# A recurrent block and two MLPs on eight cores: gate offset as a 128-row tile, constants loaded in two parts, steps on other engines, another order, and 44 idle products

## What was changed

- The tile `gate_pair` and the tile of ones grow from 64 to 128 rows, the rows added to `gate_pair` being zero.
- The 256 KB of constants become two loads, `ident` (128 x 192, identity and swap) and `maps` (128 x 256, waited for by `state_of_offset`), and the loads are issued in another order.
- `swap_parts` (three scalings) leaves `turn_by_chunk` for ScalarE; several of the low parts of weights, `mlp_offset`, `finish` and `halve_offset` go from GpSimd to VectorE; GpSimd adds eps for `x_inner` and `y_inner` itself.
- All five lists are reordered, and eleven `warm` steps of four products each (128 x 128 by 128 x 256, bf16 zeros) are put into TensorE's list: nine before `beta_bias`, one behind it, and one behind `turn_x:0`.
- Semaphores that counted steps in a row become one per step, where the steps are now on two engines.

```diff
-    const_d = din("const", [P, 4, P])
+    ident_d = din("ident", [P, P + K])
+    maps_d = din("maps", [P, 2, P])
...
-        const = sb("const_sb", [P, 4, P])
-        ident, to_real, to_imag, swap = (const[:, k, :] for k in range(4))
+        ident_sb, maps_sb = sb("ident_sb", [P, P + K]), sb("maps_sb", [P, 2, P])
+        ident, swap = ident_sb[:, 0:P], ident_sb[:, K:K + P]
+        to_real, to_imag = (maps_sb[:, k, :] for k in range(2))
...
-        gate_pair, ones_pair = sb("gate_pair", [GATE_ROWS, D], F32R), sb("ones_pair", [GATE_ROWS, P], F32R)
+        gate_pair, ones_pair = sb("gate_pair", [P, D], F32R), sb("ones_pair", [P, P], F32R)
...
         LOADS = in_order("""
-            cols:0 x:0 x:1 past:0 gate_rows:0 win:0 const:0 later_rows:0 past:1 coup:0 x:2 wout:0 x:3
-            win_rows:0 gain_rows:0 w1:0 wgate:0 w2:0""")
+            cols:0 x:0 past:0 coup:0 win:0 x:1 ident:0 past:1 wgate:0 gate_rows:0 win_rows:0 maps:0
+            gain_rows:0 x:2 x:3 wout:0 w1:0 w2:0 later_rows:0""")
         TENSOR = in_order("""
-            beta_bias:0 turn_x:0 turn_spiral:0 turn_spiral:1 turn_spiral:2 beta:0 turn_x:1 past_sum:0
-            spiral_total:0 past_sum:1 turn_spiral:3 beta:1 past_sum:2 past_sum:3 state_of_offset:0 couple:0
-            state:0 gate_product:0 turn_x:2 out:0 beta:2 gate_product:1 turn_x:3 out:1 gate_product:2
-            turn_x1:0 beta:3 gate_product:3 up:0 up:1 up:2 turn_x1:1 out:2 down:0 down:1 up:3 up:4 down:2
-            up:5 down:3 turn_x1:2 up:6 out:3 up:7 down:4 down:5 up:8 up:9 down:6 down:7 up:10 up:11
...
+            warm:0 warm:1 warm:2 warm:3 warm:4 warm:5 warm:6 warm:7 warm:8 beta_bias:0 warm:9 turn_x:0 warm:10
+            turn_spiral:0 beta:0 turn_spiral:1 turn_spiral:2 turn_x:1 turn_spiral:3 past_sum:0 past_sum:1
+            spiral_total:0 past_sum:2 past_sum:3 beta:1 couple:0 state_of_offset:0 state:0 gate_product:0
+            turn_x:2 out:0 gate_product:1 beta:2 turn_x:3 out:1 gate_product:2 turn_x1:0 beta:3 gate_product:3
+            up:0 up:1 up:2 turn_x1:1 out:2 up:3 down:0 down:1 up:4 up:5 down:2 down:3 out:3 up:6 turn_x1:2 up:7
...
         SCALAR = in_order("""
-            decay_tanh:0 half_angle_sine:0 square_sine:0 sine:0 past_sums:0 past_squares:0 move_x:0 norm_x:1
-            scale_spiral:0 scale_spiral:1 move_x:1 scale_spiral:2 scale_spiral:3 high_gate_rows:0
-            centre_rows:0 high_wup:0 copy_wout:0 norm_x:2 gate_tanh:0 move_x:2 high_wdown:0 norm_x:3
-            high_wdown:1 gate_tanh:1 move_x:3 high_wup:1 first_norm:0 first_norm:1 gate_tanh:2 plain_x1:0
-            high_x1:0 norm_x1:1 activate:0 activate:1 activate:2 gate_tanh:3 plain_x1:1 high_x1:1 activate:3
...
+            sine:0 half_angle_sine:0 decay_tanh:0 square_sine:0 past_sums:0 swap_parts:0 move_x:0
+            past_squares:0 norm_x:1 high_gate_rows:0 scale_spiral:0 scale_spiral:1 scale_spiral:2
+            scale_spiral:3 move_x:1 centre_rows:0 norm_x:2 copy_wout:0 gate_tanh:0 move_x:2 norm_x:3
+            high_wup:0 high_wdown:0 high_wup:1 gate_tanh:1 first_norm:0 move_x:3 first_norm:1 gate_tanh:2
+            plain_x1:0 high_x1:0 high_wdown:1 norm_x1:1 activate:0 activate:1 activate:2 plain_x1:1
+            high_x1:1 activate:3 activate:4 activate:5 gate_tanh:3 norm_x1:2 plain_x1:2 high_x1:2 activate:6
...
         VECTOR = in_order("""
-            split_frequency:0 angles:0 angles:1 powers:0 x_variance:0 cosine:0 x_variance:1 norm_first:0
-            spiral:0 x_mean:1 turn_by_chunk:0 turn_by_chunk:1 past_variance:0 offsets:0 past_stats:0
-            past_stats:1 past_variance:1 rotate_in:0 x_variance:2 x_variance:3 offset_share:0 rotate_in:1
-            past_dots:0 x_mean:2 x_mean:3 x_ratio:0 low_gate_rows:0 scan:0 turn_back:0 add_swing:1 scan:1
-            turn_back:1 first_tile:0 first_tile:1 x_ratio:1 rotate_in:2 first_shift:0 first_shift:1
-            first_residual:1 x1_variance:1 low_x1:0 x1_mean:1 add_swing:2 scan:2 turn_back:2 rotate_in:3
-            x_ratio:2 x_ratio:3 low_hidden:1 low_hidden:2 first_residual:2 low_x1:1 x1_variance:2
...
+            split_frequency:0 angles:0 angles:1 x_variance:0 powers:0 cosine:0 norm_first:0 spiral:0
+            chunk_turns:0 x_variance:1 x_ratio:0 turn_by_chunk:0 turn_by_chunk:1 offsets:0 x_mean:1
+            past_stats:0 past_variance:0 past_stats:1 past_variance:1 rotate_in:0 x_variance:2 x_variance:3
+            offset_share:0 x_mean:2 low_gate_rows:0 past_dots:0 rotate_in:1 scan:0 turn_back:0 add_swing:1
+            scan:1 x_mean:3 turn_back:1 first_tile:0 first_tile:1 x_ratio:1 first_shift:0 rotate_in:2
+            first_shift:1 first_residual:1 x1_variance:1 low_x1:0 x_ratio:2 x1_mean:1 scan:2 low_wup:2
+            turn_back:2 rotate_in:3 low_hidden:1 halve_offset:0 low_wdown:0 first_residual:2 low_wdown:2
+            low_x1:1 scan:3 x1_variance:2 turn_back:3 low_hidden:4 dequantise:0 x1_mean:2 x_ratio:3
...
         POOL = in_order("""
-            x_factor:0 x_factor:1 past_factor:0 past_factor:1 add_swing:0 x_inner:0 weight_rows:0 x_factor:2
-            x_factor:3 x_inner:1 x_inner:2 x_inner:3 low_wdown:0 first_factor:0 first_factor:1 low_wup:0
-            low_wup:1 low_wup:2 low_wup:3 x1_factor:1 join_turned:2 low_hidden:0 low_wdown:1 low_wdown:2
...
+            x_factor:0 x_inner:0 x_factor:1 x_inner:1 past_factor:0 past_factor:1 weight_rows:0 add_swing:0
+            x_factor:2 x_factor:3 x_inner:2 first_factor:0 low_wdown:1 first_factor:1 low_wup:0 low_wup:1
+            low_wup:3 x1_factor:1 add_swing:2 join_turned:2 low_hidden:0 low_hidden:2 x_inner:3 add_swing:3
+            low_hidden:3 low_wdown:3 x1_factor:2 join_turned:3 low_hidden:5 x1_factor:3 mlp_offset:0
...
             def inner_factor(variance, st):
                 pool.wait_ge(var_made, VARIANCE[variance])
+                inner_steps[0] += 1
+                nc.gpsimd.tensor_scalar(st.var[:, 1, :], st.mv[:, :, 1], EPS, None, ALU.add).then_inc(inner_added, 1)
+                pool.wait_ge(inner_added, inner_steps[0])
                 nc.gpsimd.tensor_tensor(st.inner, st.var[:, 1, :], minus_half[:, 0:ST], ALU.pow).then_inc(inner_made, 1)
...
-                pe.wait_ge(ones_made, 1)
+                pe.wait_ge(ones_made, 2)
...
             def state_of_offset(_):
+                pe.wait_ge(maps_in, 16)
                 pe.wait_ge(offset_made, 1)
...
-                scaled(gate_pair[:, :], gate_rows_sb[:, :]).then_inc(gate_rows_hid, 1)
+                scaled(gate_pair[0:GATE_ROWS, :], gate_rows_sb[:, :]).then_inc(gate_rows_hid, 1)
+
+            def swap_parts(_):
+                act.wait_ge(turns_made, 1)
+                act.wait_ge(ident_in, 16)
+                for k in range(NCH - 1):
+                    last = scaled(turn_part[k], swap, turn_s[:, k:k + 1])
+                last.then_inc(parts_made, 1)
...
             nc.vector.memset(ones_pair[:, :].bitcast(F32), 1.0).then_inc(ones_made, 1)
+            nc.vector.memset(gate_pair[GATE_ROWS:P, :].bitcast(F32), 0.0).then_inc(ones_made, 1)
...
                     if twice:
-                        nc.vector.tensor_scalar(st.var[:, 1, to], variance, eps, None, ALU.add)
+                        if st in st_p:
+                            nc.vector.tensor_scalar(st.var[:, 1, to], variance, eps, None, ALU.add)
...
+            def low_wup(n):
+
+                k, m = n % KT, n // KT
+                dve.wait_ge(wup_hid, k + 1)
+                nc.vector.tensor_tensor(wup_lo[:, k, columns(m)], wup_raw[:, k, columns(m)],
+                                        wup_hi[:, k, columns(m)].bitcast(F32), ALU.subtract).then_inc(wup_lod[n], 1)
...
+            def mlp_offset(g):
+                dve.wait_ge(later_rows_in, 16)
+                dve.wait_ge(x2n_done, g + 1)
+                nc.vector.tensor_tensor(rows_g[:, g, :, :], rows_g[:, g, :, :],
+                                        row("mlp_b2").unsqueeze(1).to_broadcast([P, ST, D]),
+                                        ALU.add).then_inc(x1b_done[g], 1)
...
+            def chunk_turns(_):
+                nc.vector.tensor_tensor(turn_c, chunk_powers, cos_t[:, C:C + NCH - 1], ALU.mult)
+                nc.vector.scalar_tensor_tensor(out=turn_s, in0=chunk_powers, scalar=-1.0, in1=sin_t[:, C:C + NCH - 1],
+                                               op0=ALU.mult, op1=ALU.mult).then_inc(turns_made, 1)
+
+            def swap_parts(_):
+                dve.wait_ge(turns_made, 1)
+                dve.wait_ge(ident_in, 16)
+                for k in range(NCH - 1):
+                    last = nc.vector.tensor_scalar(turn_part[k], swap, turn_s[:, k:k + 1], None, ALU.mult)
+                last.then_inc(parts_made, 1)
+
             def turn_by_chunk(step):
-
-                if step == 0:
-                    nc.vector.tensor_tensor(turn_c, chunk_powers, cos_t[:, C:C + NCH - 1], ALU.mult)
-                    link(nc.vector.tensor_tensor(turn_s, chunk_powers, sin_t[:, C:C + NCH - 1], ALU.mult))
```

(89 more changed lines are left out.)

70 lines of the change are left out of this document (35 added, 35 removed).

## The program it belongs to

```python
def attn(x, ...):                       # T = 2048, D = 256, K = 64, M = 1024
    xn = _layernorm(x, n1_g, n1_b)
    beta = jnp.einsum('btd,kd->btk', xn, in_proj_w)
    br, bi = (beta[..., :K], beta[..., K:])
    cr, ci = _eigenstate_fft(log_decay, frequency, br, bi)   # decaying complex recurrence over t
    # cr, ci: coupled within 4 heads by `coupling`
    out = jnp.einsum('btk,dk->btd', eig, out_proj_w)
    h = jax.nn.sigmoid(jnp.einsum('btd,ed->bte', xn, gate_w) + gate_b) * out
    x = x + h
    x2 = _layernorm(x, n2_g, n2_b)
    hid = jax.nn.silu(jnp.einsum('btd,md->btm', x2, mlp_w1) + mlp_b1)
    return x + jnp.einsum('btm,dm->btd', hid, mlp_w2) + mlp_b2

def ffn(x, ...):                        # w1, w2 = (q - 128) * scales, from int32
    hf = _layernorm(x) * ln_gamma + ln_beta
    z = jax.nn.silu(hf @ w1 + fc1_bias) @ w2 + fc2_bias
    return x + 0.5 * z

x = x + _layernorm(attn(_layernorm(x)))
x = x + _layernorm(ffn(_layernorm(x)))
```

## Baseline

| | before |
|---|---|
| device time, median of 3 runs | 145.59 us (145.22 to 145.77) |
| device time of the profiled execution | 145.4 us |
| its span on the slowest core of the page | 143.5 us |
| spans of the eight cores | 141.4 to 143.6 us |
| PE busy | 126.5 us (88%), 956 products |
| DVE / ACT / POOL busy | 102.9 / 97.7 / 82.2 us |
| chain that ended last | PE 73%, DVE 13%, DMA 7%, issue 4% |

### One profiled run, no edit

How to read it: one execution, slowest core, us unless ns; L and a number is a source line. 1 busy time by engine, 2 the same in 40 slices (tenths; PEclk the granted TensorE clock), 3 DMA queues, 4 the chain that set the end, 5 groups by cost and what they waited for, 6 DMA issues and landing times.

```text
span 143.5 us, 2803 instructions; the slowest of 8 cores (141.4 to 143.6 us)
## 1 busy us (share of the span) xinstructions
PE 126.5 (88%) x956; PEld 121.2 (84%) x956; DVE 102.9 (72%) x356; ACT 97.7 (68%) x210; POOL 82.2 (57%) x89
## 2 busy tenths in 40 slices
PE   0029999999999999999699999999999999999940
PEld 0028997778799999999599999999999999999940
DVE  3998998999698969997809896186991029626472
ACT  4369658779679499555959889664639784468900
POOL 3031496058819982999926399978225702805750
PEclk9999999999999999999999999999999999999998
DMA  5899994000094360260000000000000000000132
GB/s 77 226 250 294 353 252 162 2 5 0 18 379 187 43 256 0 39 244 16 0 0 5 0 0 0 5 2 2 0 5 0 0 0 5 0 0 0 73 146 73
DMA packets 3837, 11.19 MB, mean 78 GB/s; under 512 B 560, under 2 KB 1392, under 8 KB 3056
## 3 DMA queue, kind: packets, MB, share of 16 engines
q1 hardware_dynamic: 3680, 10.90, 24.4%
q10 hardware_dynamic: 144, 0.13, 0.3%
HBM read 9.98 MB, written 1.05 MB: 77 GB/s over the span
## 4 chain that ended last, share of the span: by engine, by line
PE 73%; DVE 13%; DMA 7%; issue 4%; ACT 1%; DVEq 0%
PE ps_hid L576 9%; PE ps_hid L577 9%; PE ps_hid L578 9%; DMA scales<-s 5%; PE ps_gate L648 5%; PE ps_acc L576 3%; PE ps_acc L578 3%; PE ps_acc L577 3%; PE ps_out L667 3%; PE ps_T L603 3%; PE ps_beta L637 3%; PE ps_hid L705 2%; PE ps_out L578 2%; PE ps_out L576 2%; PE ps_out L577 2%
## 5 line engine op out<-in xcount | busy, mean ns | idle before, releaser
L549 POOL TENSOR_TENSOR hid_lo<-past,hid_hi 128x512 fp32r<-128x512 f32 x18 | 23.6, 1314 | 24.9 <-ACT hid_hi L833 24.8
L1022 ACT ACTIVATE past<-ps_hid,cols_sb 128x256 f32<-128x256 f32 x36 | 15.0, 468 | 10.9 <-PE ps_hid L578 7.6
L576 PE MATMUL ps_hid<-x1T_hi,wup_hi 128*128 128x256 f32 x64 | 18.6, 290 | 1.3 <-DVE hid_lo L1430 1.3
L1430 DVE TENSOR_TENSOR hid_lo<-ps_hid,hid_hi 128x512 fp32r<-128x512 f32 x13 | 9.0, 690 | 13.4 <-ACT hid_hi L833 13.4
L577 PE MATMUL ps_hid<-x1T_lo,wup_hi 128*128 128x256 f32 x64 | 18.1, 282 | 0.0
L578 PE MATMUL ps_hid<-x1T_hi,wup_lo 128*128 128x256 f32 x64 | 18.0, 282 | 0.0
L1022 ACT ACTIVATE ps_hid<-ps_hid,cols_sb 128x256 f32<-128x256 f32 x26 | 10.5, 443 | 10.9 <-PE ps_hid L578 5.1
L576 PE MATMUL ps_hid<-yT_hi,fup_hi 128*128 128x256 f32 x62 | 17.6, 283 | 0.0
L577 PE MATMUL ps_hid<-yT_lo,fup_hi 128*128 128x256 f32 x62 | 17.5, 283 | 0.0
L578 PE MATMUL ps_hid<-yT_hi,fup_lo 128*128 128x256 f32 x62 | 17.4, 281 | 0.0
L576 PEld LDWEIGHTS ps_hid<-x1T_hi,wup_hi 128*128 128x128 f32 x64 | 12.1, 189 | 1.7 <-DVE hid_lo L1430 1.5
(11 more groups left out here) (271 smaller groups left out, 454.9 us busy)
## 6 DMA issues: line engine op xcount, KB each, us to landing
scales<-s SPq DMA_DIRECT2D x2, 1024.0 KB, 7.3
x_in<-x_own SPq DMA_DIRECT2D x4, 256.0 KB, 6.8
past<-x_past SPq DMA_DIRECT2D x2, 512.0 KB, 7.8
wup_raw<-w SPq DMA_DIRECT2D x1, 1024.0 KB, 12.6
wdown_raw<-w SPq DMA_DIRECT2D x1, 1024.0 KB, 15.0
wup_raw<-q SPq DMA_DIRECT2D x1, 1024.0 KB, 4.7
wdown_raw<-q SPq DMA_DIRECT2D x1, 1024.0 KB, 4.8
out<-rows_g SPq DMA_DIRECT2D x3, 256.0 KB, 2.5
```

The lines of the kernel that those rows point to most:

```text
L549: nc.gpsimd.tensor_tensor(low, plain, high.bitcast(F32), ALU.subtract).then_inc(low_done, 1)
L576: nc.tensor.matmul(dst, w_hi, a_hi, start=start, stop=False, **kw)
L1022: last = nc.scalar.activation(plain[:, h, :], hidden(q, h), ACT.Silu, bias=bias[:, m:m + 1])
L1430: nc.vector.tensor_tensor(low, plain, high.bitcast(F32), ALU.subtract).then_inc(direct_done, 1)
```

## Measured

Run time went down by 1.4%.

The changed kernel takes 143.53 us (median of 4 runs, 143.14 to 143.82), against 145.56 us for the kernel before in the same comparison: a ratio of 0.9859, 95% interval 0.9837 to 0.9882, or 2.0 us less.

What follows compares the result with a forecast made beforehand. TensorE was taken to set the end from about 14 us on, VectorE leading before. Gains of 1.6 + 0.8 + 0.2 = 2.6 us turn 145.6 into about 143.0 us; predicted 142.9 us, range 141.2 to 144.7 us.

Steps and rivals of the forecast that it cites:

- the start: Before TensorE's unbroken run: past_sum:0 at about 17.6 instead of 18.83 us, one more turned spiral behind it; 1.6 us gained.
- the gate offset: In the gate stage: its two products on a full 128-row tile save 4 x (0.43 - 0.24) = 0.8 us.
- the order: On TensorE, beta:1 and couple now cover the wait for past_dots; 0.2 us gained.
- the idle products matter little by themselves: Ahead of the beta products: 0.86 instead of 1.71 us for four, but most of that disappears in the wait for ScalarE.
- the rival that the prediction named: GpSimd and VectorE: low parts of weights ahead of short factors, first up waits, slots stall 0.5 us; about 147 us; slower 0.07.

## Afterwards

### Why the time fell by 2.0 us, and where the prediction was right and wrong

**The main cause.** Two small parts of the change carry most of the gain: the gate offset as a 128-row tile, and the 44 idle products (multiplications of zeros that keep TensorE busy from 1.0 us on) ahead of and between its first real ones. Without both, the changed kernel takes 146.11 us, 0.3% more than before (ratio 1.0034, 1.0005 to 1.0064); put alone into the kernel before, in its old order, they bring it to 143.87 us (0.9901, 0.9865 to 0.9937), where the whole change has 143.53 us (0.9859, 0.9837 to 0.9882). Taking out either one from the changed kernel gives back about 1.0%: 144.68 us with the 64-row tile, 144.84 us without the idle products. The reordering, the loads and the steps on other engines by themselves are no gain. Whether they add something to the two parts is open: 0.9901 and 0.9859 differ by 0.4%, as much as the intervals allow for, and the tile was not put alone into the kernel before.

**Right in direction and size: the whole, in part by luck.** The forecast was 142.9 us in 141.2 to 144.7, from a sum of 2.6 us (which gives 143.0): 1.6 for the start, 0.8 for the gate offset, 0.2 for the order. The time fell by 2.0 us between the medians. Read from the slowest cores of the two profiled executions, which lie 1.6 us apart, the start gave 1.66 us and the gate stage 1.32 us, 3.0 us together, and the MLP phase took back 1.4 us. The sum thus came near because the gate offset was taken 0.5 us too low and a loss of 1.4 us was left out.

**The start, forecast at 1.6 us.** On the slowest core of each trace the first product of past_sum:0 started at 17.84 instead of 18.67 us, 0.8 us earlier (forecast: 1.2 us), and a turned spiral of 0.44 us now runs ahead of it: 1.3 us. A further 0.4 us is what the forecast had booked as 0.2 us under the order: before, TensorE waited for a last step of VectorE ahead of its first gate_product,

```profile
24.65 0.42 DVE x2n L1207
...
25.46 0.09 DVE tiny L1207
```

and now beta:1 and couple run in that time. Together the first gate_product moved from 26.06 to 24.40 us, 1.66 us; on the mean core 1.24 us. ScalarE did become the limit there, as forecast: move_x, past_squares and norm_x:1 lead from 12.7 to 16.7 us.

**The step that failed: "the idle products matter little by themselves".** The changed kernel without them takes 144.84 us, 1.3 us more, and the kernel before with nothing but them takes 144.63 us, 0.8 us less than its 145.40. Of the 1.3 us, 0.9 us are in the span of the slowest core (142.66 against 141.73 us); the rest is time outside every core's span, and its cause stays open. Until a core's clock rises, its products take twice as long. The prediction knew that price, four beta products in 1.71 us against 0.86 us, but took it from one core and assumed that a wait for ScalarE would hide it. On some cores that holds: in the changed kernel without idle products, cores whose clock rose at 16 us began their first gate_product at 23.3 to 23.5 us, as early as the mean core with them (23.55 us). On the cores where the half pace lasts until 18 us it does not hold: TensorE then leads the chain itself from 13 us (four beta products in 2.05 us, then four stretches of 0.75 to 0.85 us), that product starts at 24.6 to 24.7 us, and the slowest core sets the time. In the kernel before, the starts were spread in the same way: on core 7, where beta:0 took 0.86 us, the first gate_product came at 23.7 us, and on core 5, where it took 1.71 us and began 1.2 us later, at 26.1 us. The Trainium skill, "TensorE: Matmul & The Clock Gate", section "What's actually happening", says that the array's clock is gated by how busy it has been recently, with two states of 1.2 and 2.4 GHz. The traces of this case agree: granted clocks of 0.50 and 1.00, and beta products of 0.43 and 0.22 us.

**The gate offset, forecast at 0.8 us, measured 1.36 us.** The pace of the two products themselves was right: in the chain of waits they fell from 0.43 to 0.24 us in each of four groups, 0.76 us. The term left out what the 64-row tile does to its full neighbours. Counted by starts, 0.29 us are saved in each group between the last full product ahead of the offset and the first product behind it (0.74 against 0.45 us), 1.15 us in all, and 0.06 to 0.1 us more in the transposes or beta products that follow three of the four. Going back to 64 rows alone made the stage 15.80 instead of 14.44 us and the kernel 144.68 instead of 143.53 us. The first weight load of the 64-row tile started 0.33 us after the load before it ended; that of the 128-row tile started at once. The Trainium skill, "TensorEngine Tiling (Array Packing)", section "Key Properties", says that a change of tiling mode drains the engine. That fits the gaps on the way in and on the way out (0.14 us between loads); the traces show the gaps and not their reason.

**The order, forecast at 0.2 us gained and nothing lost later: a second step that failed.** It won 0.4 us in the start on the slowest core and lost 1.4 us later. This is near the rival that the prediction named, several slots that stall for some 0.5 us each with a time of 147 us, at a fraction of its size. From the first up to the last product the MLP phase takes 97.7 us instead of 96.2 to 96.3 on seven of eight cores. Three gaps make 1.2 us of it: low_hidden:6 on GpSimd stands behind mlp_offset:0 (1.30 us), low_hidden:7 behind x2_factor:0 (1.08 us, and 0.95 us of waiting for VectorE ahead of it), and low_y:1 on VectorE behind rest_of_z:0 (1.93 us). The low parts of weights, which the prediction suspected, weren't what stood in front, and the first up did not wait. With the old order and the old engines from the third up on, core 0 shows none of these gaps; but that kernel waited 2.7 us for a piece of weights where the two orders meet, and so took 146.74 us. No kernel was timed that mends the three gaps alone.

**What stays open.** The kernel before with both small parts has a ratio of 0.9901, and the rest of the change without them 1.0034. Multiplied they give 0.9935, and the change has 0.9859, 1.1 us less; the intervals meet only if both errors fall the same way. In spans of the slowest core the gap is smaller: the two parts take 1.7 us off 143.65 us and the rest adds 0.3, which gives 142.3 us, and the change has 141.7 us, with four executions behind two of these figures. A possible reason, read but not isolated: where the clock falls back before the real products, the old order pays more. With the old order and idle products, core 3 (half clock from 10.0 to 16.8 us) began its first gate_product at 25.28 us against 23.07 on core 5, 2.2 us later; with the new order, idle products and 64 rows, core 3 (half clock from 10.6 to 17.4 us) began at 24.14 us against 22.88 on core 0, 1.3 us later. With the new order TensorE has about 1 us of slack there (0.95 us of waiting for ScalarE ahead of past_sum:0 on core 0, none on core 3). Such pairs are of single executions, and the cores also got their inputs at different times.

### What to carry to other kernels

In a kernel that runs on eight cores, look at when the products of each core reach full pace, and not at one core: in the kernel before, the cores whose clock rose last (18.1 to 19.4 us, against 15.0 us) began their first gate_product up to 2.4 us behind the earliest, with the same work, and idle products ahead of the real ones were worth 0.8 to 1.4 us of 145. A small product on a partial tile between full ones is priced with its neighbours: 1.36 us here for eight products of 64 rows, forecast at 0.8. A new order has to be read to its end: what it wins in one stage (0.4 to 0.5 us in the start here) it can lose in another (1.4 us), and a step put one place too early in a strict list is enough.

### What the runs showed that was not expected

- The pace of products rose at very different times on the cores of one execution. In the kernel before, beta:0 ran at half pace on core 5 (1.71 us at 16.4 us) and at full pace on core 7 (0.86 us at 15.2 us), though both had begun with real products at 9.4 to 9.6 us. The first record of the full clock stands at 18.6 and 15.0 us.
- Idle products don't secure the pace. With them the clock rose early on every core (TensorE busy from 1.0 us on), but on three of eight cores of the changed kernel it was down again to 0.50 in a stretch between 9.7 and 14.0 us. Those had waited 1.1 to 1.7 us for their input weights; of the five that kept it, three had waited 2.0 to 2.2 us and two 1.6 us, so the wait alone doesn't tell. With idle products alone in the kernel before, the clock fell on four of eight cores. Idle products that run in such a stretch can be a cost: there, 0.97 and 0.85 us for two times four in the chain of waits of the slowest core.
- A single gap in the middle of a busy stretch can cost more than itself: after the same 2.7 us of waiting in the changed kernel with the old MLP order, the granted clock of five of the eight cores fell to 0.50 (on core 6 from 47.6 to 51.0 us), and their MLP phase took 100.6 to 100.7 us, 1.5 us more than on the three that kept their clock (99.1 to 99.2 us).
- Kernels with and without idle products also differ in time that no core's span holds. In 32 executions of kernels with them the time is 1.74 to 1.84 us over the longest span; in 20 of 58 without them it is more than 2.0 us over it, up to 3.05 us. What causes it is not shown.
